# Graph attention and max pooling: the attention's last tiles in pairs, earlier bf16 splits, and hub rows in segments of 31 nodes

**Profiler page.** One profiled execution on the slowest core, in us unless ns is written; L12 is line 12 of the kernel. 1 busy time (PEld: TensorE's weight loads), 2 busy tenths in 40 slices (PEclk: granted clock), 3 DMA queues, 4 the chain that ended last, 5 costly groups with the idle time before them and its releaser, 6 DMA issues. The chain is left out here.

```text
span 2553.4 us, 19275 instructions
## 1 busy us (share of the span) xinstructions
PE 930.4 (36%) x4467; PEld 539.8 (21%) x4534; DVE 1390.5 (54%) x3504; ACT 458.6 (18%) x1519; POOL 1582.8 (62%) x1631
## 2 busy tenths in 40 slices
PE   3665165535565556235199996000000000000000
PEld 1432044313343234235144442000000000000000
DVE  6888988886656455361745554376837610012212
ACT  1641055402343145325200000000000000000000
POOL 0001677463776676784465576777767776677777
PEclk8988677777787787558599998555555555555555
DMA  9999889798987998324422234322232212221122
GB/s 346 412 384 390 289 296 337 279 308 318 385 320 279 371 388 324 84 59 115 127 60 58 79 74 137 60 60 60 73 43 51 52 49 48 48 54 53 52 51 50
DMA packets 156491, 448.43 MB, mean 176 GB/s; under 512 B 34818, under 2 KB 81732, under 8 KB 123476
## 3 DMA queue, kind: packets, MB, share of 16 engines
q1 hardware_dynamic: 80532, 311.95, 32.3%
q0 software_dynamic: 53664, 115.43, 18.5%
q10 hardware_dynamic: 22176, 19.77, 2.5%
HBM read 409.05 MB, written 37.96 MB: 175 GB/s over the span
## 5 line engine op out<-in xcount | busy, mean ns | idle before, releaser
L586 POOL DMA_INDIRECT ring<-h_table,srec x518 | 509.8, 984 | 222.9 <-issue 155.5
L658 POOL DMA_INDIRECT ring<-p_table,srec x545 | 532.7, 977 | 180.7 <-issue 164.9
L1325 DVE TENSOR_TENSOR ring<-ring 128x128 f32<-128x128 f32 (+10 forms) x309 | 150.1, 486 | 574.8 <-DMA ring<-p_table,srec 395.3
L915 PE MATMUL psV<-a_buf,bit_ident 128*128 128x512 bf16 x1024 | 302.1, 457 | 240.5 <-DMA a_buf<-in_adj 185.1
L971 PE MATMUL psH<-ring,ident 128*128 128x128 f32 x1036 | 179.9, 346 | 221.9 <-ACT trec L762 130.1
L621 POOL DMA_INDIRECT ring<-y_table,srec x198 | 194.7, 983 | 63.4 <-issue 62.8
L971 PEld LDWEIGHTS psH<-ring,ident 128*128 128x128 f32 x1036 | 171.0, 257 | 236.6 <-issue 199.6
L1097 PE MATMUL psH<-ones_row,flag_col 128*1 128x1 f32 x2 | 0.2, 163 | 577.0 <-DVEq L1549 577.0
L915 PEld LDWEIGHTS psV<-a_buf,bit_ident 128*128 128x128 bf16 x1024 | 110.0, 110 | 415.5 <-issue 259.5
L1087 PE MATMUL psV<-rec_all,a_buf 128*128 128x512 bf16 x869 | 193.8, 379 | 1.0
L658 POOL DMA_INDIRECT ring<-p_table,w_aug x108 | 102.0, 944 | 50.1 <-issue 35.5
(11 more groups left out here) (228 smaller groups left out, 1914.2 us busy)
## 6 DMA issues: line engine op xcount, KB each, us to landing
a_buf<-in_adj SPq DMA_DIRECT2D x256, 1024.0 KB
ring<-p_table,srec POOLq DMA_INDIRECT x545
ring<-h_table,srec POOLq DMA_INDIRECT x518
trec<-records ACTq DMA_DIRECT2D x63, 128.5 KB, 4.4
packed<-wbuf ACTq DMA_DIRECT2D x28, 256.0 KB, 8.0
a_buf<-packed SPq DMA_DIRECT2D x7, 1024.0 KB, 6.8
h_table<-stage POOLq DMA_DIRECT2D x16, 258.0 KB, 7.5
a_buf<-r_row SPq DMA_DIRECT2D x1, 4096.0 KB, 16.9
```

What stands on the lines that cost most here:

```text
L586: pool.indirect_dma_start(ring[:, A_AT[q] + j, :], None, h_table, bass.IndirectOffsetOnAxis(srec_u[g][:, i, LIST + j:LIST + j + 1], 0)).th ...
L658: pool.indirect_dma_start(ring[:, C_AT[n] + j, 0:D], None, p_table, bass.IndirectOffsetOnAxis(slot, 0)).then_inc(s_rows[n % BUFS], 16)
L915: last = pe.matmul(psV[n % 2][:, h * BANK:(h + 1) * BANK].rearrange("p (g n) -> p g n", n=P), bit_ident[:, k, :], rows[:, :, k, :], start= ...
L1325: dve.tensor_tensor(ring[:, at:at + h, 0:D], ring[:, at:at + h, 0:D], ring[:, at + n - h:at + n, 0:D], op)
```

**Timings so far.**

- Time, median of 3 runs: 2553.84 us (2552.18 to 2560.96)
- Profiled execution, its own time: 2555.35 us
- Its span: 2553.4 us
- Busy: PE / DVE / ACT / POOL: 930.4 / 1390.5 / 458.6 / 1582.8 us
- POOL gathers from `h_table`, 518: 509.8 us busy
- POOL gathers from `y_table`, 198: 194.7 us busy
- POOL gathers from `p_table`, 545 + 108 for hub segments: 532.7 + 102.0 us busy
- Granted TensorE clock, mean: 0.681

**Reference program.**

```python
h = relu(layernorm(x))                       # layer 0: graph attention
H = h @ W.T + b;  s = H @ a_s;  r = H @ a_r
e = leaky_relu(A * s + A * r.T, 0.2)
x = x + softmax(where(A > 0, e, -9e15), axis=1) @ H
h = relu(layernorm(x))                       # layer 1: sum, then neighbourhood maximum
out = maximum(A @ (h @ weight) + bias, 0.0)
x = x + max over the neighbours j of out[j]  # lowest float where there is none
```

**Change tried.** The last ranked tiles take two per step, and the loop ends at step 76 in place of 81 (LAST). The hub scores run two chunks a step, so that the hub's later steps come four steps earlier. Twelve of the 16 splits run in the last steps and right after the loop, and four more after the third block of bits; TensorE takes the blocks in the order of the splits and waits per block. Hub lists are cut into pieces of 31 nodes with six classes of rows (first row, end row, pieces), 7 row copies in place of 5 fill the segments, and the list of a hub row keeps 408 entries in place of 400. A wait is added ahead of `raw_scores`.

```diff
-SEG = 36
-HUB_CLASSES = [(0, 4, 11), (4, 16, 5), (16, 64, 3), (64, 128, 2)]
+SEG = 31
+HUB_CLASSES = [(0, 3, 13), (3, 6, 7), (6, 11, 5), (11, 23, 4), (23, 59, 3), (59, 128, 2)]
 HUB_TILES = 3
-HUB_KEEP = 400
+HUB_KEEP = 408
...
-STEP = [..., 64, 64, 65, 66, 67, 68, 69,
-    70, 71, 72, 73, 74, 75, 76, 77, 78, 78, 79]
+STEP = [..., 64, 64, 65, 66, 67, 68, 68,
+    69, 69, 70, 70, 71, 71, 72, 72, 73, 73, 74]
...
-    32, 33, 35, 35, 36, 38, 38, 40, 40, 41, 44, 44, 47, 47, 47, 47, 49, 49, 51, 51, 52, 53, 54, 55, 56, 57,
-    58, 59, 60, 61, 62, 62, 62, 62, 62, 62]
-HUB_SCORES, HUB_SUMS, HUB_NORM = T, T + 8, T + 12
+    32, 33, 35, 35, 36, 38, 38, 40, 40, 41, 44, 44, 47, 47, 47, 47, 49, 49, 51, 51, 52, 53, 54, 56, 56, 58,
+    58, 61, 61, 62, 62, 62, 62, 62, 62, 62]
+HUB_SCORES, HUB_SUMS, HUB_NORM = T, T + 4, T + 8
...
-SPLIT_ORDER = [3, 4, 5, 6, 0, 1, 2] + list(range(7, BATCHES))
-SPLITS = {HUB_NORM + 2: 4, HUB_NORM + 4: 3}
-SPLIT_LAST = {0: 15, 4: 26, 7: 46, 12: 62}
+BLOCK_ORDER = [1, 2, 3, 4, 5, 0, 6, 7]
+SPLIT_ORDER = [2 * b + i for b in BLOCK_ORDER for i in range(2)]
+SPLIT_LAST = {0: 46, 12: 62}
+EARLY = 12
+SPLITS = {HUB_NORM + 1 + i: 2 for i in range(EARLY // 2)}
...
             def raw_scores(q):
+                if q >= 2:
+                    act.wait_ge(s_p, q - 1)
...
-            pe.wait_ge(s_split, BATCHES)
             pe.wait_ge(s_yrow, len(TURNS))
             for c in range(DENSE_BATCHES):
-                for b in range(BLOCKS):
-                    pe.wait_ge(s_bits, c * BLOCKS + b + 1)
+                for i, b in enumerate(BLOCK_ORDER):
+                    if c == 0:
+                        pe.wait_ge(s_split, 2 * i + 2)
+                    pe.wait_ge(s_bits, c * BLOCKS + i + 1)
...
-                if HUB_SCORES <= n < HUB_SCORES + PLANES:
-                    dense_scores(0, 0, n - HUB_SCORES)
+                if HUB_SCORES <= n < HUB_SUMS:
+                    dense_scores(0, 0, 2 * (n - HUB_SCORES))
+                    dense_scores(0, 0, 2 * (n - HUB_SCORES) + 1)
...
-            while splits < BATCHES:
+            while splits < EARLY:
                 split_y(splits)
                 splits += 1
...
+                    if n == 2:
+                        for s in range(EARLY, BATCHES):
+                            split_y(s)
```

More of the change, by code:

```diff
@@ L107 @@
 C_COUNT = [a + b for a, b in zip(gather_counts(C_SLOTS), C_BASE * NC)]
-STEP = [18, 19, 20, 20, 21, 22, 22, 23, 23, 24, 25, 25, 26, 26, 27, 27, 34, 38, 40, 41, 42, 43, 44, 45, 46, 46,
-    47, 53, 54, 55, 55, 56, 57, 57, 58, 58, 59, 60, 60, 61, 61, 62, 62, 63, 63, 64, 64, 65, 66, 67, 68, 69,
-    70, 71, 72, 73, 74, 75, 76, 77, 78, 78, 79]
-BEHIND = [5, 6, 8, 8, 9, 11, 11, 13, 13, 15, 16, 16, 17, 17, 17, 17, 20, 21, 23, 24, 25, 26, 27, 27, 30, 30, 31,
-    32, 33, 35, 35, 36, 38, 38, 40, 40, 41, 44, 44, 47, 47, 47, 47, 49, 49, 51, 51, 52, 53, 54, 55, 56, 57,
-    58, 59, 60, 61, 62, 62, 62, 62, 62, 62]
-HUB_SCORES, HUB_SUMS, HUB_NORM = T, T + 8, T + 12
+STEP = [18, 19, 20, 20, 21, 22, 22, 23, 24, 24, 25, 25, 26, 26, 27, 27, 34, 38, 40, 41, 42, 43, 44, 45, 46, 46,
+    47, 53, 54, 55, 55, 56, 57, 57, 58, 58, 59, 60, 60, 61, 61, 62, 62, 63, 63, 64, 64, 65, 66, 67, 68, 68,
+    69, 69, 70, 70, 71, 71, 72, 72, 73, 73, 74]
+BEHIND = [5, 6, 8, 8, 9, 11, 11, 12, 14, 14, 16, 16, 17, 17, 17, 17, 20, 21, 23, 24, 25, 26, 27, 27, 30, 30, 31,
+    32, 33, 35, 35, 36, 38, 38, 40, 40, 41, 44, 44, 47, 47, 47, 47, 49, 49, 51, 51, 52, 53, 54, 56, 56, 58,
+    58, 61, 61, 62, 62, 62, 62, 62, 62, 62]
+HUB_SCORES, HUB_SUMS, HUB_NORM = T, T + 4, T + 8
 LAST = max(STEP[-1] + 2, HUB_NORM + 1)
@@ L208, in build @@
         x1_all = a_buf[:, 0, 0:NR * D].rearrange("p (q d) -> p q d", d=D)
-        hub_max = a_buf[:, 1, 0:11 * D].rearrange("p (s d) -> p s d", d=D)
-        hub_out = a_buf[:, 1, 11 * D:12 * D]
+        hub_max = a_buf[:, 1, 0:HUB_CLASSES[0][2] * D].rearrange("p (s d) -> p s d", d=D)
+        hub_out = a_buf[:, 1, HUB_CLASSES[0][2] * D:(HUB_CLASSES[0][2] + 1) * D]
         hub_iota_i = a_buf[:, 1, 2 * WORDS:3 * WORDS].bitcast(I32)
@@ L490, in _ @@
                 s_segst, 16)
-            sp.wait_ge(s_segst, 16 * 5)
+            sp.wait_ge(s_segst, 16 * (len(HUB_CLASSES) + 1))
             sp.dma_start(seg_slots, segments.rearrange("(z p) k -> p z k", p=P)).then_inc(s_segin, 16)
@@ L1081, in _ @@
                     pe.wait_ge(s_relu, c - 1)
-                for b in range(BLOCKS):
-                    pe.wait_ge(s_bits, c * BLOCKS + b + 1)
+                for i, b in enumerate(BLOCK_ORDER):
+                    if c == 0:
+                        pe.wait_ge(s_split, 2 * i + 2)
+                    pe.wait_ge(s_bits, c * BLOCKS + i + 1)
                     for k in range(PLANES):
                         at = (b * PLANES + k) * D
[L1086 to L1090, removed]
+                        for part in range(3):
+                            last = pe.matmul(psA[c % 2], y_part[part][:, at:at + D],
+                                             bit_rows[(c * BLOCKS + i) % 3][:, k, :],
+                                             start=(i == 0 and k == 0 and part == 0),
+                                             stop=(i == BLOCKS - 1 and k == PLANES - 1 and part == 2))
                     last.then_inc(s_bitsfree, 1)
@@ L1142, in _ @@
             dve.scalar_tensor_tensor(word_no[:], temp_g, ident[:, 1:2], temp_f, ALU.mult, ALU.add)
-            for i in range(3):
+            for i in range(len(HUB_CLASSES) - 1):
                 below, more = HUB_CLASSES[i][1], HUB_CLASSES[i][2] - HUB_CLASSES[i + 1][2]
@@ L1448, in _ @@
                 dve.wait_ge(s_wordsin[c % 2], 16 * (c // 2 + 1))
-                for b in range(BLOCKS):
-                    n = c * BLOCKS + b
+                for i, b in enumerate(BLOCK_ORDER):
+                    n = c * BLOCKS + i
                     if n >= 3:
@@ L1458, in _ @@
                     last.then_inc(s_bits, 1)
-                    if b == BLOCKS - 1:
+                    if i == BLOCKS - 1:
                         dve.drain().then_inc(s_unpacked, 1)
+                    if n == 2:
+                        for s in range(EARLY, BATCHES):
+                            split_y(s)
                     for m in sums_behind(n):
```

**After the run.** The kernel now needs 2.6% less time.

| | before | after |
|---|---|---|
| Median of 8 runs | 2556.87 us (2552.18 to 2562.27) | 2491.23 us (2485.92 to 2493.74) |
| Ratio, 95% interval | | 0.9739 (0.9726 to 0.9753) |
| Profiled execution: its span | 2553.4 us | 2489.3 us |
| First y gather, first dense matmul, first p gather | 1249.18, 1276.65, 1603.29 us | 1225.82, 1243.29, 1569.91 us |
| First p gather to the end | 950.1 us | 919.4 us |

The changed kernel is 2.6% faster, some 66 us. Of the 64.1 us between the two spans, 33.4 us are gone when the first p gather is issued (1603.29 less 1569.91), and 30.7 us go in the last stage.

The account below looks back on a forecast made before the run. It took the tail as bound by a chain through all engines, the dense stage by TensorE with POOL's y gathers, the last stage by POOL's gathers. Savings of 43 + 19 + 7 = 69 us gave 2484 us, between 2462 and 2512.

Parts of the forecast that it names:

- 43 us for the tail: Attention's tail: paired tiles and moved splits bring the first p gather, at 1603 us before, 43 us earlier.
- 19 for fewer segment gathers: Last stage: 3 x 31 hub segment gathers replace 3 x 36, 15 fewer at 1.24 us each, saving 19 us.
- 7 for fewer stops: Last stage: the third segment tile no longer waits for the ring, the second still does, saving 7 us more.
- its first y gather 35 us forward: Attention's tail: with five steps fewer, POOL's first y gather, at 1249 us before, comes some 35 us earlier.
- the first dense matmul 48: End of the tail: the first dense matmul, at 1277 us before, comes some 48 us earlier.
- the 35 expected: Attention's tail: last twelve tiles in pairs, five steps fewer, first y gather some 35 us earlier.
- Nine splits no longer stand between the loop and the matmuls: Between attention loop and dense stage: nine splits gone from there, part of the first dense matmul's 48 us.
- Paces itself by both: Dense stage up to the first p gather: y gathers and dense matmuls both set its pace; that gather 43 us earlier.
- 26 us forecast: Last stage: 19 us from 15 fewer segment gathers and 7 us from a ring wait that goes.
- as laid out by hand: Ring's 64 slots: second tile of 31 overlaps the first by one slot and waits, the third doesn't; 7 us go.
- The strongest way to slower: Hub lists: a row exceeds its tighter room, dense computation follows, adding 625 us, over 3100 us; chance of slower 0.02.

**Why the prediction was right, and which terms were off.**

The main cause of the gain is twofold. The dense matmuls start 33.4 us earlier, and everything behind them moves with them; with this part alone the kernel took 0.9838 of its time before. And the last stage, bound by GpSimd's gathers, has 15 fewer of them and fewer stops for the ring; with this part alone the kernel took 0.9891.

**2484 us forecast, 2491 measured.** The sum was 43 us for the tail, 19 for fewer segment gathers and 7 for fewer stops, together 69; about 66 went. With the segments alone changed the median fell by 26 us (2531.33 against 2557.72), which leaves some 39 for the tail; the tail alone gave 42 (2522.27 against 2564.56, on another chip). In the one pair of profiles the tail has 33.4 and the last stage 30.7 us, but profiles of the same tail differ: with the segments alone changed, the first p gather came at 1609.8 us in place of 1603.3, and in three kernels with the whole new tail (all changes, the old segments, segments of 33) at 1569.9 to 1571.6, so 32 to 40 us.

**The tail's 43 us came near partly by luck.** The prediction saw GpSimd waiting for y rows and reckoned that five steps fewer would bring its first y gather 35 us forward and the first dense matmul 48. Taking both to set the stage, it put the first p gather between the two. In the pair of profiles they came 23.4 and 33.4 us forward (29.9 and 39.7 against the later of the two profiles of the old tail). The matmul alone sets the stage, as shown below, so by the prediction's own figure the term should have been 48. Too much for the matmul, and too little for leaning on y gathers that set nothing, partly cancelled.

**What the steps cost: the hub's doubled chunks were left out.** A chunk is one eighth of the hub rows' scores on DVE. To bring the hub's later steps forward, two run in a step where one did, and the prediction has no term for that. DVE's first scores of four tiles, in the timeline of the kernel before: two steps lie between the first two rows, and the step of the last chunk between the last two.

```profile
1066.09 0.17 DVE L1308 SCALAR_TENSOR_TENSOR e_sc<-e_sc 128x15 f32<-128x15 f32 x1 [12.38 <-ACT e_sc L743]
...
1093.52 0.17 DVE L1308 SCALAR_TENSOR_TENSOR e_sc<-e_sc 128x8 f32<-128x8 f32 x1 [2.24 <-ACT e_sc L743]
...
1136.25 0.17 DVE L1308 SCALAR_TENSOR_TENSOR e_sc<-e_sc 128x6 f32<-128x6 f32 x1 [2.06 <-ACT e_sc L743]
...
1157.53 0.17 DVE L1308 SCALAR_TENSOR_TENSOR e_sc<-e_sc 128x6 f32<-128x6 f32 x1 [12.72 <-ACT e_sc L743]
```

In the timeline of the kernel after the same two steps lie between the first two rows, and the step of the last two chunks between the second and the third:

```profile
1067.41 0.18 DVE L1314 SCALAR_TENSOR_TENSOR e_sc<-e_sc 128x15 f32<-128x15 f32 x1 [8.58 <-ACT e_sc L748]
...
1099.49 0.16 DVE L1314 SCALAR_TENSOR_TENSOR e_sc<-e_sc 128x8 f32<-128x8 f32 x1
...
1126.52 0.17 DVE L1314 SCALAR_TENSOR_TENSOR e_sc<-e_sc 128x7 f32<-128x7 f32 x1 [13.42 <-ACT e_sc L748]
```

The two steps took 27.4 us before and 32.1 after, the step of the last chunk 21.3 and 27.0: 10.4 us more. The score at 1099.49 follows the second chunk with no idle time, so DVE had become the limit there. In all three profiles with one chunk a step, one of them the changed kernel with its steps put back and the added wait ahead of `raw_scores` left in, these stretches took 26.6 to 27.4 and 21.3 us; in all five with two, 30.8 to 32.1 and 27.0.

The pairs were priced about right. DVE's close of the last ranked tile, the scaling of its sum, came 20.8 us earlier (1218.36 for 1239.17) in spite of these 10.4, so five steps fewer gave some 31 us, an estimate from these rows, for the 35 expected. Before, steps with one tile came mostly 9.8 to 10.8 us apart, as DVE's first scores of two of them show in its timeline:

```profile
1180.73 0.17 DVE L1308 SCALAR_TENSOR_TENSOR e_sc<-e_sc 128x5 f32<-128x5 f32 x1 [8.53 <-ACT e_sc L743]
...
1191.17 0.17 DVE L1308 SCALAR_TENSOR_TENSOR e_sc<-e_sc 128x5 f32<-128x5 f32 x1 [8.22 <-ACT e_sc L743]
```

DVE's first score of paired steps, in the timeline of the kernel after:

```profile
1141.26 0.17 DVE L1314 SCALAR_TENSOR_TENSOR e_sc<-e_sc 128x6 f32<-128x6 f32 x1 [10.33 <-ACT e_sc L748]
...
1155.84 0.17 DVE L1314 SCALAR_TENSOR_TENSOR e_sc<-e_sc 128x6 f32<-128x6 f32 x1 [9.36 <-ACT e_sc L748]
...
1169.93 0.17 DVE L1314 SCALAR_TENSOR_TENSOR e_sc<-e_sc 128x5 f32<-128x5 f32 x1 [9.34 <-ACT e_sc L748]
```

A pair costs 14.1 and 14.6 us here. The hub's sums, which moved into these same steps, are part of it. TensorE's timeline for one such step of the kernel after (L1023 is the hub's, L976 the pair's sum of slots):

```profile
1163.33 1.13 PE L1023 MATMUL psV<-stage,hn 128*128 128x128 f32 x8 [0.48 <-DMA stage<-h_table]
1164.30 1.28 PE L976 MATMUL psH<-ring,ident 128*128 128x128 f32 x10
```

DVE had scaled the pair's rows by 1160.6 us, but their sums stand behind the hub's work in TensorE's order and begin at 1164.3. How the remaining time of a pair divides was not tested.

**"Nine splits no longer stand between the loop and the matmuls" was mis-counted.** Four of the nine still stand there, and behind DVE's last close it was 12 splits before and 8 after. From that close to the first dense matmul the time fell from 37.5 to 24.9 us, by 12.6. What the pairs and the new splits are worth depends on each other: on top of the new segments, which alone took 2531.33 us, the pairs by themselves gave some 19 us (2511.87), the new splits by themselves 14 (2517.27), and both together 40 (2491.23), by medians of runs that spread over 5 to 8 us. With the splits put back, the first dense matmul came 18.0 us later than after the whole change; with the steps put back, 21.6 us later.

**"Paces itself by both" failed.** The stage up to the first p gather is set by the dense matmuls alone: 326.6 to 327.8 us from the first of them to that gather, in eight kernels. With the y gathers started 21.1 us later by index fills on GpSimd that nothing reads, its waits for y sums fell from 47.4 to 26.3 us, and the kernel took 0.975 of the time before, against 0.9739.

**The last stage was right: 26 us forecast.** The pair of profiles shows 30.7; over all profiles, segments of 36 (two) take 948.5 us on average and segments of 31 (five) 921.8, which is 26.7 us. The pieces in the two traces: 15 gathers at 1.25 us, 18.7; the third segment tile's wait, 7.42 to 0.30 us, as laid out by hand; the second's, 7.17 to 6.13, for it still overlaps the first by one slot; and the first's, 3.49 to 0.30 us, which the prediction left out. That makes 30.0 us. With segments of 33, where two tiles don't fit in the ring, the third's wait came back at 6.97 us, and the last stage took 936.2 us.

The stop itself can be read from the chain of waits of the kernel after, ahead of the second segment tile:

```profile
2095.36 2.64 DMA ring<-p_table,w_aug
2098.02 2.16 DVE ring L1331
...
2103.72 0.97 POOL ring L661
```

The last row of the first segment tile lands 2.64 us after its gather began, of which GpSimd shows 0.94 as busy; then DVE's tree of maxima runs, and only then is the slot free. The Trainium skill's page "Perfetto Trace Analysis", section "DMA Instruction — SWDGE (GPSIMD)", says that such an instruction's end in the profile is the end of descriptor generation and not of the data's movement. The trace agrees that the data land later than that end: 0.94 us on the engine, 2.64 us to the landing.

**The strongest way to slower did not come.** No hub row's list exceeded its new room; the dense computation didn't run.

**What to carry to other kernels.**

Where two engines run beside each other through a stage, look which one has waits in it: here the other set the end, and starting the first 21 us later changed next to nothing (0.975 of the time before, against 0.9739). When steps are merged, price the work that is packed tighter to make room for them too: here it took back a third of what the merged steps saved. In a ring of buffers, a size that lets two tiles fit pays beyond the work that it saves, and the layout can be worked out.

**What the runs showed of the hardware that was not expected.**

A gather's descriptor work on GpSimd takes longer beside some of VectorE's operations. The timeline of VectorE in the kernel before, during one chunk of hub scores:

```profile
1119.16 1.23 DVE L1352 SCALAR_TENSOR_TENSOR V<-V 128x1024 f32<-128x1024 f32 x1
...
1121.08 1.23 DVE L1355 TENSOR_TENSOR a_buf<-a_buf,V 128x1024 f32<-128x1024 f32 x1
1122.38 1.22 DVE L1357 TENSOR_REDUCE hub_m<-a_buf 128x1 f32<-128x1024 f32 x1
```

The timeline of GpSimd in the same kernel and stretch:

```profile
1119.51 1.70 POOL L586 DMA_INDIRECT ring<-h_table,srec  x1 [0.30 <-issue]
1121.51 1.60 POOL L586 DMA_INDIRECT ring<-h_table,srec  x1 [0.30 <-issue]
1123.42 0.94 POOL L586 DMA_INDIRECT ring<-h_table,srec  x1 [0.31 <-issue]
```

The two gathers beside the hub scores took 1.70 and 1.60 us, the next one 0.94. In the last stage of the kernel after, one beside a tree's two-input maxima of 1920 elements took 2.26 us. Of GpSimd's 1001 indirect transfers behind 1040 us in the kernel before, 45 took over 1.2 us, and each of them overlaps an operation of VectorE with two inputs; of the 750 that overlap none, none took over 1.1 us. The hub scores are the same work before and after, so this changes little in the comparison. The Trainium skill's page "GPSIMD Engine Reference", section "Specifications", says that GpSimd shares its SBUF interfaces with VectorE and contends with VectorE instructions that have two SBUF inputs or run in a two-port mode. The longer gathers beside two-input operations agree with it; how one holds the other was not tested.
